# An audio encoder on one core: experts' sums in small pieces, the second half's importance earlier in its round, other filling of the last convolution rounds

## The chip, the cores and the metric

One core of one Trainium2 chip runs the whole program. The metric is the device time of one execution in microseconds (us). The engines are PE (matrix products; PEld loads its weights), DVE (vector), ACT (functions by table), POOL (GpSimd) and SP, which here only issues transfers. Each engine takes its instructions strictly in the order in which they are written; between engines there are counting semaphores.

## The reference

64 clips of 10240 samples. In short, with all shapes:

```python
h = relu(cnorm(conv(x, w0, b0, 5, 3)))      # (64, 128, 2048); cnorm: over the 128 channels
h = relu(cnorm(conv(h, w1, b1, 4, 2)))      # (64, 128, 512)
h = relu(cnorm(conv(h, w2, b2, 2, 1)))      # (64, 128, 256)
h = relu(cnorm(conv(h, w3, b3, 2, 1)))      # (64, 128, 128)
f = transpose(h)                            # (64, 128 steps, 128)
z = gelu(gelu(f @ mlp_w1 + mlp_b1) @ mlp_w2 + mlp_b2)      # 128 -> 512 -> 512
imp = sigmoid(z @ mlp_w3 + mlp_b3) + 1e-5
imp = imp / sum(imp over steps) * 64
cs = cumsum(imp); p = max(cs[:, :, None] - arange(64), 0)  # pooling weights: differences of p
h = relu(cnorm(wmat^T f))                   # (64, 128, 64): 128 steps pooled to 64
h = h + attention(layernorm(h), Wq, Wk, Wv) # softmax over 128 rows, width 64
# then two layers of routed experts on layernorm(h), one route per clip:
#   h = relu(mean over the one shared expert + Wr[l, route] h + h), and the residual
```

## The kernel before, in words

Clips go in groups of four (GS = 4), 16 groups (NG = 16). Five stages overlap.

**Convolution rounds.** Round g (0 to 18) does conv1 of group g, conv2 of group g-1 and conv3 of group g-2. PE first does conv1, then the `variances` of the round before (L986, all squared tiles of that round against a selector, one result for all), then the `bcast`s (L997), which spread the inverse roots RS over the 128 rows of a bank, one per tile, then conv3 and conv2 (L961, twelve products a tile). Between variances and bcasts stands a chain over three engines: DVE `vs` L809 and four reciprocals L818, ACT the square root L632 (with a table load ahead of it and one behind it, as GELU has another table), DVE four steps to RS (L825 to L836). Behind a bcast: DVE `normalise` (L769), ACT `relu` (L602), DVE `split` (L788, L790) into a high and a low part, POOL the borders (L509), and then PE may begin conv3 or conv2 of that data. Behind a convolution ACT's `centre` writes the sum and its square (L581, L583), which the next variances wait for.

**Filling.** Rounds 16 (NG), 17 (NG+1) and 18 have no conv1. To have work there the engines' programs are generators: `pull(ahead_steps, n)` takes the next n steps of the importance network and writes them at that place. The numbers n, written out by hand for PE, ACT (`gelu_ahead` is one step) and DVE, set the order of this stretch.

**Importance network (MLP).** A step of PE is three products of 128x512 (L1363). The first layer's 128-row chunk has one step, the second layer's four. A group takes 20 steps, in the order of MLP_ORDER, then four products for the logits (L1376); four first-layer steps of group 0 stand ahead of all. Behind each chunk: GELU on ACT (L1275), and for the first layer a split on DVE (L1319, L1321). A GELU frees the bank for a later chunk, and of the first four each also waits for the split of the one before, as they share a buffer. The second layer of a group waits until all four chunks are split (`z_low`).

**Experts' sums.** After the convolutions SP loads the expert matrices (`wx`, 128 x 2 x 16 x 129) and the shared one (`wsh`). POOL adds wsh to all of wx, one instruction for each layer (L1246, 2064 elements a partition), and the identity to the matrices in a third (L1249, 4096 elements). SP's fetches of one expert per clip (L1458) wait for `tail_summed` and for the last logits.

**Importance of a half.** 32 clips at a time: DVE `importance_add` (two memsets, a sum L1129 over the logit rows that SP has carried out), ACT `importance_sigmoid` (L1135, with a table load), DVE `importance_cumulate` (five small steps to the running sum cs, L1144 to L1152), PE `importance_turn` (L1160, two small transposes), ACT `importance_out` (L1167). The first half's lies in the MLP; the second's in round 0 of the tail.

**Tail.** Rounds k = -2 to 8, two groups in each of four parts (front: pooling; first: the norm and queries, keys, values; second: softmax and residual; experts). The order in a round is written out per engine; the steps of rounds -2 and -1 are mixed into the end of the MLP (PRIMED). PE's importance_turn stands at the end of round 0; behind it stand the scores of round 1 (L1764).

Of the kernel before, what the change touches and what calls it, by code (L numbers as in the profile page):

```python
# [291 lines left out]

TAIL_LOADS = 9


# [108 lines left out]
def convolutions(nc, a, sb, s, bank):  # L404
# [122 lines left out]
    def scalar(act, ahead_steps):  # L527
# [90 lines left out]
        def step(g, par):  # L618
# [30 lines left out]
            elif g == NG:  # L649
                order = [gelu_ahead] * 3 + relus[:5] + [gelu_ahead] + relus[5:] + centres + [gelu_ahead]  # L650
            elif g == NG + 1:
                order = [gelu_ahead] * 2 + relus[:2] + [gelu_ahead] * 2 + relus[2:] + centres + [gelu_ahead]
            else:
                order = relus
            for work in order:
# [215 lines left out]
    def tensor(pe, ahead_steps):  # L871
# [131 lines left out]
        def step(g, par):  # L1003
# [28 lines left out]
            if g >= NG:  # L1032
                pull(ahead_steps, 2)
            if has(g, "batch"):
                variances(g - 1, 1 - par)
            if g >= NG:
                pull(ahead_steps, 10)
            if conv1_on:
# [11 lines left out]
            elif conv1_on:  # L1050
                pull(ahead_steps, 2)
                conv3(g, {2: spread_next, 10: spread_next})
                pull(ahead_steps, 1)
                conv2(g, 0, {})
                pull(ahead_steps, 1)
                conv2(g, 1, {})
            elif g == NG:
                for pieces in (0, 1, 1, 1, 1):
                    spread_next()
                    pull(ahead_steps, pieces)  # L1060
                conv3(g, {4: spread_next, 8: spread_next})
                pull(ahead_steps, 2)
                conv2(g, 0, {})
                conv2(g, 1, {})
            elif g == NG + 1:
                for pieces in (0, 3, 3):
                    spread_next()
                    pull(ahead_steps, pieces)
                conv3(g, {})
# [122 lines left out]
def importance_mlp(nc, a, sb, s, bank):  # L1192
# [49 lines left out]
    def gpsimd(pool):  # L1242
        pool.wait_ge(tail_loaded, 16 * TAIL_LOADS)
        for part in range(2):
            shared_part = wsh[:, part, :].unsqueeze(1).broadcast_to([P, NE, EW])
            nc.gpsimd.tensor_tensor(wx[:, part], wx[:, part], shared_part, ALU.add).then_inc(tail_summed, 1)  # L1246
        pool.wait_ge(tail_summed, 2)
        mats = wx[:, :, :, 0:P].rearrange("p l e h -> p (l e) h")
        nc.gpsimd.tensor_tensor(mats, mats, ident[:, :].unsqueeze(1).broadcast_to([P, 2 * NE, P]), ALU.add)\  # L1249
            .then_inc(tail_summed, 1)  # L1250
        pool.wait_ge(imp_in, 32)
        pool.wait_ge(half.ready, 2)
        for q in range(SLOTS):
            pooling_weights(nc, pool, sb, s.wm_ahead, q * 3, wm_ready, q)
# [164 lines left out]
def pool_attend_experts(nc, a, sb, s, bank, out):  # L1419
# [29 lines left out]
    def sync(sp):  # L1449
        sp.wait_ge(tail_summed, 3)  # L1450
        sp.wait_ge(s.logit_sums, NG)
# [53 lines left out]
    def scalar(act):  # L1505
# [47 lines left out]
        for k in rounds:  # L1553
# [6 lines left out]
            for q in groups(k, "first"):  # L1560
                first(q)
                yield
            for q in groups(k, "experts"):
                hidden0(q)
                yield
# [15 lines left out]
            if k == 0:  # L1581
                importance_sigmoid(nc, act, half, sb)
                importance_out(nc, act, half, sb, bank[W:2 * W])

    def vector(dve):
# [79 lines left out]
        for k in rounds:  # L1665
# [3 lines left out]
            for q in groups(k, "front"):  # L1669
                features(q)  # L1670
                yield
            for q in groups(k, "first"):
                moments_first(q)
                yield
# [6 lines left out]
            if k == 0:  # L1681
                importance_add(nc, dve, half, sb, s)
            for q in groups(k, "second"):
# [14 lines left out]
            for q in groups(k, "first"):  # L1698
                values(q)
                yield  # L1700
            if k == 0:
                importance_cumulate(nc, dve, half, sb)

# [289 lines left out]
```

## Time and profile before

| | us |
|---|---|
| median of 3 runs (1205.25 to 1208.02) | 1205.38 |
| the profiled execution | 1204.8 |
| its span | 1203.0 |
| PE busy | 1080.7 (90%) |
| DVE busy | 801.0 (67%) |
| ACT busy | 625.0 (52%) |
| POOL busy | 306.4 (25%) |

The profiled execution's own time is 1.8 us over its span, and 0.6 us under the median. The chain that ended last lies on PE for 67% of the span and on DVE for 21%. Where PE idles the granted clock (PEclk, a share of full speed) may fall too; both are read by stretch.

### The profile page before, as it was taken

The page shows a single profiled execution, that of the slowest core. Times are in us where ns is not written, and L with a number is a line of the kernel's source. Part 1 is how long each engine was busy: PE and PEld are TensorE (multiplying, and loading weights), DVE is VectorE, ACT ScalarE, POOL GpSimd, SP SyncE. Part 2 cuts the span into 40 slices and gives each one's busy share as a digit, 9 for nine tenths or more (in the row PEclk, how much of TensorE's full clock was granted, in tenths as well). Part 3 has the DMA queues.
Part 4 walks back from the last instruction along what each step waited for, and adds up shares of the span by engine and source line. Part 5 has one row for each costly group of instructions (what it writes and reads, how often), then busy time and mean ns, then how long its engine had stood idle before and what let it go on. Part 6 is the DMA issues. An engine that isn't in the chain of part 4 may idle for free.

```text
span 1203.0 us, 16284 instructions
## 1 busy us (share of the span) xinstructions
PE 1080.7 (90%) x5159; PEld 814.9 (68%) x5178; DVE 801.0 (67%) x1786; ACT 625.0 (52%) x1163; POOL 306.4 (25%) x758
## 2 busy tenths in 40 slices
PE   5754999999999999999999987885999999499897
PEld 4643677777777777777677665664777777378686
DVE  5996367667766677667766786646334563789983
ACT  2433455566656665566656665542334333366565
POOL 1454221222122221212222210005000522446641
PEclk9556999999999999999999999997999999889998
DMA  3453111101111211101111100011000000211222
GB/s 127 136 170 115 37 28 28 37 22 28 25 37 28 71 28 28 31 25 28 28 37 28 28 1 1 0 51 42 1 1 1 1 2 1 71 37 54 77 63 59
DMA packets 46356, 48.44 MB, mean 40 GB/s; under 512 B 14811, under 2 KB 43518, under 8 KB 43646
## 3 DMA queue, kind: packets, MB, share of 16 engines
q1 hardware_dynamic: 40626, 29.96, 8.0%
q0 software_dynamic: 5120, 17.31, 6.0%
q8 instruction: 42, 0.69, 0.3%
q14 instruction: 44, 0.36, 0.1%
q10 hardware_dynamic: 524, 0.12, 0.0%
HBM read 25.14 MB, written 13.63 MB: 32 GB/s over the span
## 4 chain that ended last, share of the span: by engine, by line
PE 67%; DVE 21%; ACT 5%; issue 4%; DMA 1%; POOL 1%; ACTq 0%; another core or an unknown queue 0%; DVEq 0%; POOLq 0%
PE bank L937 26%; PE bank L1363 16%; PE bank L961 11%; PE bank L919 5%; DVE Xa L1651 3%; PE bank L986 3%; DVE A L759 2%; PE bank L997 2%; DVE st L1589 2%; DVE ps L728 2%; PE bank L1376 1%; DVE A L1319 1%; DVE red L715 1%; DVE mv L1593 1%; DVE rr L827 1%
## 5 line engine op out<-in xcount | busy, mean ns | idle before, releaser
L937 PE MATMUL bank<-A,wc 128*128 128x512 f32 x1536 | 413.7, 406 | 0.0
L937 PEld LDWEIGHTS bank<-A,wc 128*128 128x128 f32 x1536 | 292.4, 190 | 74.1 <-ACT sq L583 11.7
L759 DVE SCALAR_TENSOR_TENSOR A<-bank,A 128x512 fp32r<-128x512 f32 x256 | 171.7, 682 | 139.5 <-ACT A L570 139.2
L570 ACT ACTIVATE A<-bank 128x512 fp32r<-128x512 f32 x256 | 149.8, 599 | 133.0 <-PE bank L919 128.5
L1363 PE MATMUL bank<-A,R 128*128 128x512 f32 x768 | 189.2, 400 | 19.8 <-DVE A L1321 15.2
L1363 PEld LDWEIGHTS bank<-A,R 128*128 128x128 f32 x768 | 146.5, 192 | 52.0 <-DVE A L1321 12.5
L961 PE MATMUL bank<-A,wc 128*128 128x512 f32 x576 | 155.5, 409 | 1.4 <-DVE A L790 1.4
L581 ACT ACTIVATE Y<-bank,bc 128x512 f32<-128x512 f32 x112 | 77.0, 688 | 123.4 <-PE bank L937 88.3
L919 PE MATMUL bank<-R,W 128*128 128x512 f32 x256 | 107.3, 422 | 33.0 <-DMA R<-scratch 25.3
L961 PEld LDWEIGHTS bank<-A,wc 128*128 128x128 f32 x576 | 109.6, 190 | 26.6 <-DVE A L790 2.3
L1275 ACT ACTIVATE Y<-bank,cols 128x512 f32<-128x512 f32 x64 | 44.0, 688 | 137.3 <-PE bank L1363 137.1
L1319 DVE CAST A<-sq 128x512 fp32r<-128x512 f32 x64 | 40.9, 639 | 111.7 <-ACT sq L1275 111.6
L487 POOL DMA_DIRECT2D R<-scratch x64 | 34.0, 531 | 296.3 <-PE bank L919 291.5
L769 DVE TENSOR_TENSOR N<-bank,Y 128x512 f32<-128x512 f32 x112 | 76.8, 688 | 25.0 <-PE bank L997 23.6
L919 PEld LDWEIGHTS bank<-R,W 128*128 128x128 f32 x256 | 48.9, 192 | 61.6 <-issue 28.0
L602 ACT ACTIVATE AF<-N,cols 128x512 f32<-128x512 f32 x96 | 78.1, 849 | 13.8 <-DVE N L769 13.8
L583 ACT ACTIVATE sq<-bank,bc 128x512 f32<-128x512 f32 x112 | 76.2, 680 | 0.0
L509 POOL CAST A<-A 128x2 fp32r<-128x2 f32 (+1 forms) x96 | 19.6, 204 | 221.5 <-DVE A L790 221.5
L1483 POOL TENSOR_TENSOR sd<-sd,power 128x4 f32<-128x4 f32 (+1 forms) x48 | 43.8, 917 | 104.4 <-DVE sd L1596 102.2
L790 DVE TENSOR_TENSOR A<-AF,A 128x512 fp32r<-128x512 f32 x96 | 66.6, 694 | 3.3
L818 DVE RECIPROCAL iv<-vs 128x128 f32<-128x128 f32 x72 | 64.7, 927 | 0.1
L1275 ACT ACTIVATE sq<-bank,cols 128x512 f32<-128x512 f32 x64 | 43.9, 689 | 25.8 <-PE bank L1363 23.4
(160 smaller groups left out, 1440.1 us busy)
## 6 DMA issues: line engine op xcount, KB each, us to landing
scratch<-S SPq DMA_DIRECT2D x44, 256.0 KB, 2.2
R<-scratch POOLq DMA_DIRECT2D x64, 176.0 KB, 3.3
GW<-wx SPq DMA_DIRECT2D x64, 129.0 KB, 2.2
R<-scratch POOLq DMA_DIRECT2D x64, 88.0 KB, 3.6
xs<-in_xpad SPq DMA_DIRECT2D x1, 2562.5 KB, 9.8
wx<-in_wr SPq DMA_DIRECT2D x1, 2064.0 KB
out<-O SPq DMA_DIRECT2D x16, 128.0 KB, 2.1
wraw<-in_wconv SPq DMA_DIRECT2D x1, 1024.0 KB, 5.0
```

Source lines behind the costliest of these rows:

```text
L570: nc.scalar.activation(A0[:, slot, 0, r, 1:T1 + 1], P0[r % 2][:, :], ACT.Relu).then_inc(h0_high, 1)
L581: nc.scalar.activation(sums_of(par, tile), src[:, :], ACT.Identity, bias=bias)
L583: nc.scalar.activation(squares_of(par, tile), src[:, :], ACT.Square, bias=bias).then_inc(y_done, 1)
L602: nc.scalar.activation(dst, src, ACT.Relu, scale=cols[:, CG + level - 1:CG + level], bias=cols[:, CN + level - 1:CN + level]).then_inc(rel ...
L759: nc.vector.scalar_tensor_tensor(A0[:, slot, 1, r, 1:T1 + 1], P0[r % 2][:, :], 0.0, A0[:, slot, 0, r, 1:T1 + 1].bitcast(F32), ALU.max, ALU ...
L769: nc.vector.tensor_tensor(N[:, slot, :], RB[norms_par(g, par, n)][:, :], sums_of(1 - par, tile), ALU.mult)\
L790: nc.vector.tensor_tensor(lo, src, hi.bitcast(F32), ALU.subtract).then_inc(al_done, 1)
L919: nc.tensor.matmul(P0[r % 2][:, :], W0[:, :], R[:, slot, :].rearrange("p (e r q) -> p r e q", e=2 * CHUNKS, r=4)[:, r], start=True, stop=T ...
L937: mm = nc.tensor.matmul(CONV[s % 2][:, :], wc1[:, w, tap, :], A0[:, s % 2, x, r, o:o + T1], start=(n == 0), stop=(n == 23))
L961: mm = nc.tensor.matmul(dst[:, :], wc23[:, wp, first + tap, :], buf[:, x, psi, cl, o:o + w], start=(n == 0), stop=(n == 11))
L1275: nc.scalar.activation(dst, bank[z_bank(n)][:, :], ACT.Gelu, bias=cols[:, b:b + 1]).then_inc(z_gelu, 1)
L1363: mm = nc.tensor.matmul(bank[z_bank(n)][:, :], lhs, rhs, start=(kc == 0 and at == 0), stop=(kc == depth - 1 and at == 2))
```

## The change

Five edits.

1. POOL first adds the identity to the two shared matrices (256 elements a partition), and then adds the shared part to wx in eight pieces of four experts (516 elements a partition). SP waits for nine counts instead of three.
2. In the tail's round 0 DVE's importance_add goes ahead of the first moments, importance_cumulate goes from the round's end to behind the first layer norm, and ACT's sigmoid from the round's end to ahead of the experts' and the probabilities' copies. PE's turn and ACT's csT copies stay.
3. In round 15 PE pulls its last two steps one convolution later each.
4. In rounds 16 to 18 PE pulls 0+15, 2+14 and 2+14 steps around the variances instead of 2+10 each time, and fewer between the bcasts and convolutions.
5. ACT pulls three GELUs ahead of the relus in rounds 17 and 18 (before: two, and none).

```diff
+SUMMED = 4
...
             elif g == NG + 1:
-                order = [gelu_ahead] * 2 + relus[:2] + [gelu_ahead] * 2 + relus[2:] + centres + [gelu_ahead]
+                order = [gelu_ahead] * 3 + relus[:2] + [gelu_ahead] + relus[2:] + centres + [gelu_ahead]
             else:
-                order = relus
+                order = [gelu_ahead] * 3 + relus
...
             if g >= NG:
-                pull(ahead_steps, 2)
+                pull(ahead_steps, 0 if g == NG else 2)
             if has(g, "batch"):
                 variances(g - 1, 1 - par)
             if g >= NG:
-                pull(ahead_steps, 10)
+                pull(ahead_steps, 15 if g == NG else 14)
...
                 conv3(g, {2: spread_next, 10: spread_next})
-                pull(ahead_steps, 1)
                 conv2(g, 0, {})
                 pull(ahead_steps, 1)
                 conv2(g, 1, {})
+                pull(ahead_steps, 1)
...
                 conv3(g, {4: spread_next, 8: spread_next})
-                pull(ahead_steps, 2)
+                pull(ahead_steps, 1)
...
             elif g == NG + 1:
-                for pieces in (0, 3, 3):
+                for pieces in (0, 2, 2):
...
         pool.wait_ge(tail_loaded, 16 * TAIL_LOADS)
+        mats = wsh[:, :, 0:P]
+        nc.gpsimd.tensor_tensor(mats, mats, ident[:, :].unsqueeze(1).broadcast_to([P, 2, P]), ALU.add)\
+            .then_inc(tail_summed, 1)
+        pool.wait_ge(tail_summed, 1)
         for part in range(2):
-            shared_part = wsh[:, part, :].unsqueeze(1).broadcast_to([P, NE, EW])
-            nc.gpsimd.tensor_tensor(wx[:, part], wx[:, part], shared_part, ALU.add).then_inc(tail_summed, 1)
-        pool.wait_ge(tail_summed, 2)
-        mats = wx[:, :, :, 0:P].rearrange("p l e h -> p (l e) h")
-        nc.gpsimd.tensor_tensor(mats, mats, ident[:, :].unsqueeze(1).broadcast_to([P, 2 * NE, P]), ALU.add)\
-            .then_inc(tail_summed, 1)
+            shared_part = wsh[:, part, :].unsqueeze(1).broadcast_to([P, SUMMED, EW])
+            for e in range(0, NE, SUMMED):
+                some = wx[:, part, e:e + SUMMED, :]
+                nc.gpsimd.tensor_tensor(some, some, shared_part, ALU.add).then_inc(tail_summed, 1)
...
-        sp.wait_ge(tail_summed, 3)
+        sp.wait_ge(tail_summed, 1 + 2 * NE // SUMMED)
...
             for q in groups(k, "first"):
                 first(q)
                 yield
+            if k == 0:
+                importance_sigmoid(nc, act, half, sb)
...
             if k == 0:
-                importance_sigmoid(nc, act, half, sb)
                 importance_out(nc, act, half, sb, bank[W:2 * W])
...
             for q in groups(k, "front"):
                 features(q)
                 yield
+            if k == 0:
+                importance_add(nc, dve, half, sb, s)
...
                 layer_norm(0, H0, q)
                 yield
             if k == 0:
-                importance_add(nc, dve, half, sb, s)
+                importance_cumulate(nc, dve, half, sb)
...
                 values(q)
                 yield
-            if k == 0:
-                importance_cumulate(nc, dve, half, sb)
```

PE in the round 18 before, from the variances on (L1363 a step's products, `Fp` or `wc` in them the first layer, `R` the second; L1376 logits; L997 the only bcast of the round):

```order
L986 MATMUL bank<-sq,selV 32x512 [waits vs_done,y_done]
L1363 MATMUL bank<-A,R 128x512 x6
L1363 MATMUL bank<-A,R 128x512 [waits z_gelu,z_low]
L1363 MATMUL bank<-A,R 128x512 x11
L1376 MATMUL bank<-Y,cols 1x512 [waits logit_rows,z_gelu]
...
L1363 MATMUL bank<-A,R 128x512 [waits z_gelu]
L1363 MATMUL bank<-A,R 128x512 x5
L997 MATMUL bank<-RS,selB 128x512 [waits n_done,parts_done]
L1363 MATMUL bank<-A,R 128x512 x6
```

The same place of the changed kernel (L1366, L1379 and L998 are the same lines, shifted):

```order
L987 MATMUL bank<-sq,selV 32x512 [waits vs_done,y_done]
L1366 MATMUL bank<-A,R 128x512 x6
L1379 MATMUL bank<-Y,cols 1x512 [waits logit_rows,z_gelu]
...
L1366 MATMUL bank<-A,R 128x512 [waits z_gelu]
L1366 MATMUL bank<-A,R 128x512 x11
L1366 MATMUL bank<-wc,W 128x512 [waits z_gelu]
L1366 MATMUL bank<-wc,W 128x512 x2
L1366 MATMUL bank<-wc,W 128x512 [waits z_gelu]
L1366 MATMUL bank<-wc,W 128x512 x2
L1366 MATMUL bank<-A,R 128x512 [waits z_gelu]
L1366 MATMUL bank<-A,R 128x512 x11
L998 MATMUL bank<-RS,selB 128x512 [waits n_done,parts_done]
```

Between the variances and the bcast there are now 14 steps instead of 10.

PE before, from conv2's first tile of round 15 to the variances of round 16:

```order
L1363 MATMUL bank<-Fp,W 128x512 [waits z_gelu]
L1363 MATMUL bank<-Fp,W 128x512 x2
L961 MATMUL bank<-A,wc 128x512 [waits y_done,al_done]
...
L1363 MATMUL bank<-Fp,W 128x512 [waits z_gelu]
L1363 MATMUL bank<-Fp,W 128x512 x2
L961 MATMUL bank<-A,wc 128x512 [waits y_done,al_done]
...
L1363 MATMUL bank<-A,R 128x512 [waits z_gelu,z_low,w2_low]
L1363 MATMUL bank<-A,R 128x512 x5
L986 MATMUL bank<-sq,selV 32x512 [waits vs_done,y_done]
```

The same place of the changed kernel:

```order
L962 MATMUL bank<-A,wc 128x512 [waits y_done,al_done]
...
L1366 MATMUL bank<-Fp,W 128x512 [waits z_gelu]
L1366 MATMUL bank<-Fp,W 128x512 x2
L962 MATMUL bank<-A,wc 128x512 [waits y_done,al_done]
...
L1366 MATMUL bank<-Fp,W 128x512 [waits z_gelu]
L1366 MATMUL bank<-Fp,W 128x512 x2
L987 MATMUL bank<-sq,selV 32x512 [waits vs_done,y_done]
L1366 MATMUL bank<-A,R 128x512 [waits z_gelu,z_low,w2_low]
```

Each of the two tiles now stands ahead of the step that it followed, and the second layer stands behind the variances.

DVE before, in the tail's round 0, around the second half's first sum (Xa the first layer norm, prob_sums the residual's begin):

```order
L1651 TENSOR_SCALAR Xa<-H,mv,sd 128x64 x3
L1125 MEMSET ones 32x128
L1126 MEMSET cs 32x1
L1129 TENSOR_REDUCE impn<-LG 32x128 [waits logits_in1,logits_in0]
L1639 RECIPROCAL prob_sums<-bank 128x4 [waits attended]
```

The two places of the changed kernel (FT the pooling's features, st the first moments):

```order
L1606 COPY FT<-bank 128x512 [waits pooled,f_turned] x2
L1126 MEMSET ones 32x128
L1127 MEMSET cs 32x1
L1130 TENSOR_REDUCE impn<-LG 32x128 [waits logits_in1,logits_in0]
L1593 BN_STATS st<-H 128x6 [waits h0_ready]
...
L1655 TENSOR_SCALAR Xa<-H,mv,sd 128x64 x3
L1145 TENSOR_SCALAR impn<-imp 32x128 [waits imp_steps1]
L1147 TENSOR_REDUCE isum<-impn 32x1 [waits imp_steps1]
L1149 RECIPROCAL isum<-isum 32x1 [waits imp_steps1]
L1151 TENSOR_SCALAR imp<-impn,isum 32x128 [waits imp_steps1]
L1153 SCALAR_TENSOR_TENSOR cs<-ones,imp 32x128 [waits imp_steps1]
L1643 RECIPROCAL prob_sums<-bank 128x4 [waits attended]
```

The whole chain now stands ahead of the residual; before, its last five stood behind all of the round's work.

## Rows read from the trace of the kernel before

**Rows 1.** The windows view: busy us (x instructions) by engine, PEclk, DMA share, GB/s

```profile
120.00:717.00 597.00, 590.81 (x2546) 429.14 (x2560) 407.08 (x660) 354.56 (x573) 123.86 (x540) 1.00 0.12 30
717.00:803.00 86.00, 68.94 (x280) 47.90 (x284) 56.55 (x96) 46.20 (x64) 4.74 (x20) 0.94 0.00 1
799.00:801.00 2.00, 2.00 (x6) 1.51 (x6) 0.69 (x1) 1.25 (x2) 0.00 (x0) 0.50 0.00 0
823.70:842.00 18.30, 6.23 (x23) 4.02 (x23) 13.03 (x5) 1.37 (x2) 10.94 (x2) 0.63 0.00 0
1040.50:1051.20 10.70, 0.00 (x0) 0.00 (x0) 10.39 (x34) 0.89 (x2) 9.35 (x11) 0.69 0.35 100
```

**Rows 2.** The timeline of PE: start, us, line, operands, count [idle before <-releaser]

```profile
720.28 1.55 PE L1363 MATMUL bank<-Fp,W 128*128 128x512 f32 x3 [3.33 <-ACT sq L1275]
...
732.27 1.63 PE L1363 MATMUL bank<-A,R 128*128 128x512 f32 x6 [3.17 <-DVE A L1321]
733.83 1.92 PE L986 MATMUL bank<-sq,selV 128*32 128x512 f32 x14
...
744.63 0.38 PE L997 MATMUL bank<-RS,selB 128*128 128x512 bf16 x1 [1.87 <-DVE RS L836]
...
766.35 1.67 PE L1363 MATMUL bank<-Fp,W 128*128 128x512 f32 x6
...
773.83 0.38 PE L997 MATMUL bank<-RS,selB 128*128 128x512 bf16 x1 [3.06 <-DVE RS L836]
...
780.64 3.07 PE L961 MATMUL bank<-A,wc 128*128 128x512 f32 x12 [0.45 <-DVE A L790]
...
798.62 2.85 PE L1363 MATMUL bank<-A,R 128*128 128x512 f32 x6 [4.26 <-DVE RS L836]
```

**Rows 3.** The timeline of ACT, the second of the first four GELUs

```profile
723.55 0.69 ACT L1275 ACTIVATE sq<-bank,cols 128x512 f32<-128x512 f32 x1 [2.17 <-DVE A L1321]
```

**Rows 4.** The timeline of PE, three logits and the stall between

```profile
811.44 1.04 PE L1376 MATMUL bank<-Y,cols 128*1 128x512 f32 x8
...
818.06 5.66 PE L1363 MATMUL bank<-A,R 128*128 128x512 f32 x24
835.79 4.91 PE L1363 MATMUL bank<-A,R 128*128 128x512 f32 x12 [12.07 <-DVE A L1321]
840.63 1.04 PE L1376 MATMUL bank<-Y,cols 128*1 128x512 f32 x8
...
855.49 1.04 PE L1376 MATMUL bank<-Y,cols 128*1 128x512 f32 x8
```

**Rows 5.** The timeline of POOL, the experts' sums

```profile
817.58 8.61 POOL L1246 TENSOR_TENSOR wx<-wx,wsh 128x2064 f32<-128x2064 f32 x2 [36.48 <-DMA route<-in_route]
```

**Rows 6.** The timeline of DVE beside them

```profile
818.28 3.84 DVE L1319 CAST A<-sq 128x512 fp32r<-128x512 f32 x1 [1.93 <-ACT sq L1275]
822.15 4.59 DVE L1321 TENSOR_TENSOR A<-sq,A 128x512 fp32r<-128x512 f32 x1
```

**Rows 7.** The timeline of POOL in the tail, a sum of 512 elements

```profile
1045.30 1.08 POOL L1180 TENSOR_TENSOR steps_between<-cs_less_n 128x512 f32<-128x512 f32 x1
```

**Rows 8.** The timeline of PE in the tail, the second half turned

```profile
1051.26 0.42 PE L1160 MATMUL bank<-ident,cs 32*128 32x32 f32 x2 [10.80 <-DVE cs L1152]
```

**Rows 9.** The timeline of DVE in the tail, rounds 0 to 2

```profile
1036.89 1.04 DVE L1129 TENSOR_REDUCE impn<-LG 32x128 f32<-32x512 f32 x1
...
1050.24 0.97 DVE L1152 TENSOR_TENSOR_SCAN cs<-ones,imp 32x128 f32<-32x128 f32 x1
1054.14 0.69 DVE L1630 TENSOR_REDUCE mx<-bank 128x4 f32<-128x512 f32 x1 [2.94 <-PE bank L1764]
...
1059.61 0.60 DVE L1589 BATCH_NORM_STATS2 st<-H 128x6 f32<-128x64 f32 x4 [1.97 <-ACT H L1509]
...
1080.29 0.61 DVE L1589 BATCH_NORM_STATS2 st<-H 128x6 f32<-128x64 f32 x4 [0.70 <-ACT H L1509]
```

## The prediction

> **What bounds the kernel now.** I read the busy time by stretch first, then PE's timeline where a stretch has gaps, then the engines that end the gaps. From 120 to 717 us PE is busy 590.8 of 597 us at granted clock 1.00, so only stretches with gaps can give time back. There are three [rows 1]: 717 to 803 (68.9 of 86.0 busy, clock 0.94), 823.7 to 842 (6.2 of 18.3, clock 0.63) and 1040.5 to 1051.2 (nothing). Parts A, B and C below take them in this order. Behind 1051 DVE sets the pace: its first moments of two rounds stand 20.68 us apart (1059.61 to 1080.29), with 0.70 us idle before the second [rows 9]. What the clock costs is seen behind a gap: from 799 to 801 it is 0.50, the 1.2 GHz level [rows 1], and six products take 2.85 us [rows 2] where six in row 766.35 take 1.67.
>
> **Part A, the last convolution rounds (edits 3 to 5).** The gaps from 717 to 803 add to 17.1 us (86.0 less 68.94); six of them stand in [rows 2]: 3.33, 3.17, 1.87, 3.06, 0.45, 4.26. A step (three products) takes 0.7 us at full clock: 24 products take 5.66 [rows 4]. A convolution tile of twelve takes 2.9 (3.07 to the end of its last) [rows 2].
>
> Round 15 to 16. PE is free at 720.28 - 3.33 = 716.95. Conv2's first tile no longer stands behind the step that waits for GELU 0; its splits came out of DVE before that time, I assume, since it would otherwise have shown a wait of its own behind 720.28. So tile to 719.9, step at 720.3 (0.4 wait), second tile to 723.9. The last step waits for GELU 1, which starts at 723.55 and takes 0.69 [rows 3]: 0.4 wait, done at 724.9. Now GELUs 2 and 3 and the splits between them run in series (each waits for the split before it, as the 2.17 in rows 3 shows), with the two centres between: 0.69 for a GELU, 1.1 for a split, 1.3 for a centre. That puts the last centre at 727.4 (a new wait of 2.5 us), the variances, 1.92 long, to 729.3, and the last split to 729.4. Before, the second layer started at 732.27 with the variances still to come [rows 2]: gain 2.9 + 1.9 = 4.8.
>
> Round 16. From 729.4 thirteen steps take until about 738.5, the next three to 740.6, with 0.3 of waiting for a bank behind ACT's table loads. RS is ready at about 739.1: variances at 729.3, then the same chain as before, which took 744.6 - 735.8 = 8.9 us, and up to 1 us more where ACT's third GELU is late. So the bcast no longer waits; it goes at 740.6 with 3 steps more behind it than before at 744.63. Standing gain 4.0 + 3 x 0.7 = 6.1. From bcast to conv3 nothing is different.
>
> Round 17. Before, the bcast came 5.8 us after the third chunk's products (768.02 to 773.83 [rows 2]), of which 3.06 idle. Now ten steps, 7 us, cover these 5.8. New: the second layer's third chunk needs a bank that GELU 15 frees, behind the second table load (0.9 wait). The bcast goes at 769.7 with 6 more steps done: 4.1 + 4.2 = 8.3. Between bcast and conv3 there are 4 steps instead of 6, so conv3 waits for its split about 1.6 us instead of 0.45.
>
> Round 18. The same with 14 steps: the 4.26 goes, 0.9 comes. The bcast goes at 792.0 instead of about 798.5, with 8 more steps: 6.5 + 5.6 = 12.1. And the steps behind it run at full clock, which before cost 1.7 us (2.85 + 2.03 for twelve products, by 3.2). The next group's logits (before 811.44 [rows 4]) then stand at about 798.0: **13.4 us** earlier. ACT's three extra GELUs cost nothing: they are due work taken ahead of a relu that has nothing urgent behind it in round 18.
> Bounds: at the best all gaps and the slow clock go, 17.1 + 5 = 22, less the 4 to 5 us of waits that the tiles' own chain keeps: 16. At the worst each new wait (0.4, 0.4, 2.5, 0.3, 0.9, 1.6, 0.9, and the conv3 wait of 1.0 that stays) is half as long again and two more gaps bring the slow clock (1.6 each): 13.4 - 4 - 3 = 6.
>
> **Part B, the experts' sums (edit 1).** Each of the three long POOL instructions holds up DVE: the cast of 818.28 takes 3.84 us, the subtraction behind it 4.59, while POOL's first two run from 817.58 for 8.61 [rows 5, 6]. DVE gets in each time one of POOL's ends, and only then. PE waits 12.07 for these splits and then runs at the low clock [rows 4]; logits to logits is 840.63 - 811.44 = 29.2 instead of the 14.9 of the next period. The stall costs 14.3 us in all.
> Now POOL works 8 x 516 + 256 elements instead of 8224. At 1.08 us for 512 [rows 7] that is 8 x 1.08 + 0.54 = 9.2 us instead of 17.1. An instruction of DVE waits at most for one piece, 1.1 us. DVE's splits normally end 3.2 us before PE wants them (two pairs of 1.1 from 818.28, so 820.5; PE wanted them at 835.79 - 12.07 = 823.7 [rows 4, 6]). Also the burst moves: it starts 19 us after round 18's bcast (798.6 to 817.58), so at 811, and the logits now stand at 798.0 and 812.9. The pair that PE waits for comes 6.8 us behind the logits, at 819.7, when the burst (to 820.2, or 821 with DVE's turns) is nearly over. I take 0.4 us of remaining stall: gain **13.9 us**. Bounds: 14.3 (none left), and 6: all four instructions of a badly placed double pair wait for the whole burst, 9.2 - 3.2 = 6 of stall and 2 of low clock.
> The Trainium skill ("SBUF — State Buffer", section "Who interferes with whom") says that DVE and GpSimd share a port pair, that "Whoever issues first gets the shared pair for the whole instruction", and that the issue order decides who blocks. By it the wait per DVE instruction is one POOL piece only if DVE's instruction counts as issued before the next piece; the two rows agree with that reading for long pieces (4.2 us each), and no row shows it for pieces of 1.1 us. If POOL's next piece won each time, the sum would be by the lower bound above.
>
> **Part C, the second half's importance (edit 2).** PE waits 10.80 us until 1051.26 for cs [rows 8], behind all of DVE's round 0 [rows 9]. Now DVE computes cs about 12 us sooner, at about 1039.7 by the old clock, before PE has finished its own round (1040.5, then about 1 later). But DVE itself is the pace here, and its work is the same, so not 10.8 but only DVE's own idle time comes back. Its idle before the scores (2.94) goes wholly, as the scores are done 5 us ahead. The 1.97 before the moments becomes the usual 0.70: 1.27, and the two small idles between (0.4) go. importance_add fills 0.7 us that DVE idles at its new place. The scan takes 0.97 beside POOL's weights and would be about 0.4 off them. That makes 2.94 + 1.27 + 0.4 + 0.7 + 0.5 = 5.8; against it, the sum (1.04) may wait for the last logit rows on their way, up to 0.6, and the next maxima stand beside POOL, 0.35. I take **5.0 us**. What it delays: ACT's PT copies by 1.9 us (table load 1.28 and the sigmoid), and PE's attend with them, into a gap that PE has anyway, as it waits for DVE's layer norm. Bounds: 5.8; and 2, if DVE waits at the cumulate for a late sigmoid and gives the 2.94 back. Below nothing only by the same wait longer than 5 us, for which ACT would have to be 6 us late.
>
> **Sum.** 13.4 + 13.9 + 5.0 = 32.3. Against the execution's own time, 1204.8 - 32.3 = **1172.5 us**. The median of before is 0.6 higher; I leave the forecast there.
>
> **Rivals.** (1) *The gaps of part A move instead of closing.* The chain over DVE, ACT, DVE, the table loads and the splits stays as long as it was, and PE's steps are only handed out otherwise; new waits at the banks and at conv3 are certain. For: my own list of new waits sums to 8 us. Against: the step counts cover 5.8 us with 7. Gain 7 instead of 13.4: 1179. (2) *Small pieces starve DVE.* Part B's lower bound, 6: 1180. Against it is the place of the burst. (3) *C gives nothing*, as DVE is the pace and something else of it is late: 1177. (4) *The other side:* PE now runs nearly without a pause from 700 to 1025. If the granted clock fell to the 1.2 GHz level under such load, each microsecond of work would cost one more; from 36 us of work on, the whole gain is gone. At 50 us: 1204.8 - 32.3 + 50 = 1222. Against it stand 597 us of nearly unbroken work at 1.00 [rows 1]; the clock was low only behind gaps. (5) *The change doesn't do what it says*: the steps land in the same waits and the time stays at 1205; each of the three gaps would have to come back in full.
>
> **How the numbers follow.** Forecast 0.72 (1168.5 to 1177 by itself), rival 1: 0.11, rival 2: 0.07, rival 3: 0.06, rival 4: 0.02, rival 5: 0.02. The range 1167 to 1181 takes in the first three rivals and, downward, part A's best end. Within 0.3% (3.6 us, about what a measurement of this kernel can tell from no change) only rival 5 ends: 0.02; slower rival 4: 0.02; faster the rest, 0.96.
>
> **What would show it.** A: between 717 and 795 no gap before a bcast over 0.5 us, and new ones of 2.5 before the variances of round 16 and 1.6 before round 17's conv3; the third logits at about 798. B: no wait of PE for a split over 1 us near 820, DVE's casts there 1 to 1.6 us long, POOL's last piece ending about 9 to 10 us after its first starts. C: PE's turn of cs without a wait, DVE going from its values to the next maxima without idling, first moments of rounds 1 and 2 still 20.7 apart. Wrong would be: a gap before a bcast of over 2 us, casts that last as long as the whole burst, a DVE wait at cumulate, or a clock under 1.00 where PE doesn't pause.

## The result and the profile after

| | before | after |
|---|---|---|
| median of 4 runs each, one chip | 1205.59 us (1205.25 to 1208.02) | 1175.86 us (1174.83 to 1176.26) |
| the profiled execution | 1204.8 | 1175.61 |
| its span | 1203.0 | 1173.8 |
| PE, DVE busy | 1080.7, 801.0 | 1079.3, 788.9 |

The ratio is 0.9748, with a 95% interval of 0.9731 to 0.9765: 29.7 us less. The forecast was 1172.5, so the median lies 3.4 us over it. Of the 32.3 us that it promised, 29.7 came by the medians and 29.2 between the two profiled spans.

The windows view of after (columns as in [rows 1]):

```profile
717.00:803.00 86.00, 77.71 (x329) 51.94 (x332) 60.94 (x104) 49.73 (x69) 5.38 (x22) 0.98 0.01 1
728.50:730.00 1.50, 1.47 (x8) 0.36 (x11) 0.38 (x2) 0.69 (x1) 0.00 (x0) 0.58 0.02 5
730.00:732.00 2.00, 2.00 (x11) 0.26 (x4) 0.74 (x2) 0.00 (x0) 0.00 (x0) 0.50 0.00 0
...
815.00:833.00 18.00, 18.00 (x87) 12.93 (x86) 9.03 (x10) 6.55 (x10) 10.56 (x8) 1.00 0.01 2
```

From 717 to 803 PE now idles 8.3 us instead of 17.1. Where POOL's sums stand beside it (815 to 833) it has no idle time at all, at granted clock 1.00; before, the stall was 12 us long there [rows 4]. PE's timeline from 717 to 835, as in [rows 2] (the rows with a wait, one bcast without, and the third and fourth logits):

```profile
721.36 0.96 PE L1366 MATMUL bank<-Fp,W 128*128 128x512 f32 x3 [0.51 <-ACT sq L1278]
725.38 0.97 PE L1366 MATMUL bank<-Fp,W 128*128 128x512 f32 x3 [0.24 <-ACT sq L1278]
728.53 3.48 PE L987 MATMUL bank<-sq,selV 128*32 128x512 f32 x14 [2.18 <-ACT sq L584]
741.14 2.34 PE L1366 MATMUL bank<-A,R 128*128 128x512 f32 x9 [0.65 <-ACT Y L1278]
743.55 0.38 PE L998 MATMUL bank<-RS,selB 128*128 128x512 bf16 x1
...
748.42 1.21 PE L962 MATMUL bank<-A,wc 128*128 128x512 f32 x4 [0.98 <-DVE A L791]
769.94 3.04 PE L1366 MATMUL bank<-A,R 128*128 128x512 f32 x12 [0.94 <-ACT Y L1278]
...
777.96 3.07 PE L962 MATMUL bank<-A,wc 128*128 128x512 f32 x12 [1.52 <-DVE A L791]
792.68 9.22 PE L1366 MATMUL bank<-A,R 128*128 128x512 f32 x36 [0.99 <-ACT Y L1278]
...
801.83 1.04 PE L1379 MATMUL bank<-Y,cols 128*1 128x512 f32 x8
816.81 1.04 PE L1379 MATMUL bank<-Y,cols 128*1 128x512 f32 x8
```

None of the bcasts waits any more. The third logits come at 801.83 instead of 811.44, and the fourth 14.98 us behind them instead of 29.19. This execution reached the first of these steps 1.09 us later than before (712.13 to 713.22), in a stretch that the change doesn't touch; a second profile of the same kernel has it at 712.30. So part A is read from the first step to the third logits: 99.31 before, 88.61 after (88.58 in the second profile). After's number is steady: the five profiles with edits 3 to 5 and nothing else changed in the stretch show 88.45 to 88.62. Before's isn't. The kernels of parts B and C alone (below) have before's code there and take 102.71 and 101.58 from the first step to the third logits. So part A gains 10.7 us against the profile from which the prediction was worked out, and 13.0 or 14.1 against the two others.

POOL's and DVE's timelines beside the sums, as in [rows 5, 6]:

```profile
814.18 0.73 POOL L1246 TENSOR_TENSOR wsh<-wsh,ident 128x256 f32<-128x256 f32 x1 [35.77 <-DMA route<-in_route]
814.99 10.57 POOL L1253 TENSOR_TENSOR wx<-wx,wsh 128x516 f32<-128x516 f32 x8
...
819.50 0.43 DVE L1322 CAST A<-sq 128x512 fp32r<-128x512 f32 x1 [7.54 <-ACT sq L1278]
819.97 1.58 DVE L1324 TENSOR_TENSOR A<-sq,A 128x512 fp32r<-128x512 f32 x1
821.47 1.42 DVE L1322 CAST A<-sq 128x512 fp32r<-128x512 f32 x1
...
824.42 1.42 DVE L1322 CAST A<-sq 128x512 fp32r<-128x512 f32 x1
825.88 0.69 DVE L1324 TENSOR_TENSOR A<-sq,A 128x512 fp32r<-128x512 f32 x1
```

The first cast beside the burst still takes 0.43 us; each of the next four instructions waits for one piece (1.4 to 1.6 us), and the one behind the burst's end is short again (0.69). And DVE in the tail, as in [rows 9]: the running sum, the maxima of rounds 0 and 1, and the first moments of rounds 1 and 2:

```profile
1003.26 0.69 DVE L1634 TENSOR_REDUCE mx<-bank 128x4 f32<-128x512 f32 x1 [17.72 <-PE bank L1768]
...
1014.50 0.42 DVE L1153 TENSOR_TENSOR_SCAN cs<-ones,imp 32x128 f32<-32x128 f32 x1
1025.89 0.68 DVE L1634 TENSOR_REDUCE mx<-bank 128x4 f32<-128x512 f32 x1
1030.45 0.60 DVE L1593 BATCH_NORM_STATS2 st<-H 128x6 f32<-128x64 f32 x4 [1.34 <-ACT H L1512]
...
1051.13 0.61 DVE L1593 BATCH_NORM_STATS2 st<-H 128x6 f32<-128x64 f32 x4 [0.71 <-ACT H L1512]
```

The maxima of round 0 stand at 1027.10 in before. From there to round 1's first moments it was 32.51 us (1059.61) and is now 27.19: part C gives 5.3. The sum closes: -1.1 (the late start) + 10.7 + 14.2 + 5.3 = 29.1, against 29.2 between the spans.

### The profile page after: what moved, and what is told of

Its sections match the earlier page's. It is cut to its first block, busy times and chain, and to the rows that moved or that the text cites. A ratio compares the mean times of both kernels' runs of the same rounds, so it can differ in the third digit from the quotient of the medians.

```text
span 1173.8 us, 16290 instructions
## 1 busy us (share of the span) xinstructions
PE 1079.3 (92%) x5159; PEld 812.3 (69%) x5178; DVE 788.9 (67%) x1786; ACT 624.5 (53%) x1163; POOL 300.6 (26%) x764
## 4 chain that ended last, share of the span: by engine, by line
PE 67%; DVE 20%; ACT 5%; issue 4%; DMA 1%; POOL 1%; another core or an unknown queue 1%; ACTq 0%; DVEq 0%; POOLq 0%
PE bank L938 26%; PE bank L1366 16%; PE bank L962 11%; PE bank L920 5%; DVE Xa L1655 3%; PE bank L987 3%; DVE A L760 2%; PE bank L998 2%; DVE st L1593 2%; DVE ps L729 2%; PE bank L1379 1%; DVE red L716 1%; DVE mv L1597 1%; DVE rr L828 1%; ACT A L571 1%
## 5 line engine op out<-in xcount | busy, mean ns | idle before, releaser
L1366 PE MATMUL bank<-A,R 128*128 128x512 f32 x768 | 185.6, 395 | 3.1 <-ACT Y L1278 2.6
L1366 PEld LDWEIGHTS bank<-A,R 128*128 128x128 f32 x768 | 143.5, 188 | 40.1 <-ACT Y L1278 4.7
L1322 DVE CAST A<-sq 128x512 fp32r<-128x512 f32 x64 | 31.6, 493 | 96.3 <-ACT sq L1278 96.1
```

Of the source, the lines that this page charges most:

```text
L1366: mm = nc.tensor.matmul(bank[z_bank(n)][:, :], lhs, rhs, start=(kc == 0 and at == 0), stop=(kc == depth - 1 and at == 2))
```

## The experiments

Four runs take the change apart. Before gave 1207.16 us (1205.77 to 1210.43) beside them.

**Part A alone** (edits 3 to 5; the sums and the importance as before).

```diff
-                pull(ahead_steps, 10)
+                pull(ahead_steps, 15 if g == NG else 14)
...
             elif g == NG + 1:
-                for pieces in (0, 3, 3):
+                for pieces in (0, 2, 2):
```

> The kernel before with edits 3 to 5 alone (order and number of the network's steps on PE, GELUs on ACT). My theory: the third logits come 10.7 us earlier, as in the changed kernel once the 1.1 us that it already lagged at round 15's end is taken off. The long sums then fall at another phase: they begin 2.6 us ahead of the fourth logits instead of 6.1 behind the third, the cast that waits comes when the second of them runs and the subtraction behind it waits for the third to end, at 831.3 where PE wants the splits at 829.1 and gets them at 835.3. So a stall of 6.2 and 2 of low clock, 8.2, instead of 14.3. Total 1205.6 - 10.7 - 6.1 = 1188.8. Rival (parts are independent, the sums cost 14.3 wherever they fall): 1205.6 - 10.7 = 1194.9.

Measured: 1190.25 us (1188.57 to 1192.41), ratio 0.9853 (0.9828 to 0.9878), 16.9 us less. PE's, POOL's and DVE's timelines:

```profile
802.16 1.04 PE L1376 MATMUL bank<-Y,cols 128*1 128x512 f32 x8
817.14 1.04 PE L1376 MATMUL bank<-Y,cols 128*1 128x512 f32 x8
835.10 4.48 PE L1363 MATMUL bank<-A,R 128*128 128x512 f32 x12 [5.81 <-DVE A L1321]
839.51 1.04 PE L1376 MATMUL bank<-Y,cols 128*1 128x512 f32 x8
...
814.49 8.46 POOL L1246 TENSOR_TENSOR wx<-wx,wsh 128x2064 f32<-128x2064 f32 x2 [35.72 <-DMA route<-in_route]
823.02 8.29 POOL L1249 TENSOR_TENSOR wx<-wx,ident 128x4096 f32<-128x4096 f32 x1
...
823.27 8.59 DVE L1321 TENSOR_TENSOR A<-sq,A 128x512 fp32r<-128x512 f32 x1
```

The same three long instructions now cost a wait of 5.8 us instead of 12.07. POOL begins them when the tail's loads have landed (the wait of 35.72 us in its row), and PE's logits have moved forward against that: from the third logits to POOL's start it was 817.58 - 811.44 = 6.1 us [rows 4, 5] and is 12.3 now, so the splits that meet the long instructions are those that PE wants later. The stalled period is 839.51 - 817.14 = 22.4 instead of 29.2. By the traces part A brings 10.7 by its own stretch (88.62 here, against 99.31) and 6.8 of part B's gain, 17.5 together. The interval of the times, 14.7 to 20.8 us less, is too wide to tell this from the 19.8 that the 13.0 of the other profile would give with the same 6.8.

**Part B alone** (edit 1).

```diff
-        sp.wait_ge(tail_summed, 3)
+        sp.wait_ge(tail_summed, 1 + 2 * NE // SUMMED)
```

> The kernel before with edit 1 alone (small sums on POOL). Theory: the burst begins 6.1 us behind the third logits, in the middle of the pair that PE waits for. Each DVE instruction waits for one piece, about 1.47 us from start to start, so the four end at about 824.2 where PE wants them at 823.7: 0.5 us of stall instead of 14.3. Total 1191.8. Rival (small pieces only help because the burst fell well in the changed kernel; at this phase they starve DVE for the whole burst): 6 us of stall and 2 of low clock, 1199.

Measured: 1191.86 us (1190.93 to 1196.37), ratio 0.9868, 15.3 us less. Here the eight pieces begin at 822.38, and beside them stand the very splits that PE wants next:

```profile
822.38 11.21 POOL L1253 TENSOR_TENSOR wx<-wx,wsh 128x516 f32<-128x516 f32 x8
...
823.09 0.78 DVE L1322 CAST A<-sq 128x512 fp32r<-128x512 f32 x1 [1.93 <-ACT sq L1278]
823.90 1.57 DVE L1324 TENSOR_TENSOR A<-sq,A 128x512 fp32r<-128x512 f32 x1
...
826.86 1.58 DVE L1324 TENSOR_TENSOR A<-sq,A 128x512 fp32r<-128x512 f32 x1
```

That is before's place, 6.1 us behind the logits of 816.26, where the long sums cost 14.3. Yet PE has no wait and the period is 831.42 - 816.26 = 15.2 us. DVE isn't starved: it gets in at every end of a piece. The margin is thin, though. The four instructions end at 828.44, and PE wants them 12.3 us behind the logits, as in before, so at 828.5. Rival 2 of the prediction falls, and not by the burst's new place, on which the prediction had leaned: it falls at the old one too.

This profile, and that of part C alone below, also show how much the granted clock varies over the same code. In all three profiles PE waits 3.17 us before the first second-layer step of round 16. In before full clock followed: 1.63 us for six products and 1.92 for the variances [rows 2]. Here the six products take 2.90 us and the variances 3.28. With part C alone the variances take 3.45 (PE's timeline of that run):

```profile
731.97 1.73 PE L1363 MATMUL bank<-A,R 128*128 128x512 f32 x6 [3.17 <-DVE A L1321]
733.63 3.45 PE L986 MATMUL bank<-sq,selV 128*32 128x512 f32 x14
```

The granted clock from 734 to 736 is 1.00 in before and 0.50 in both of these.

**Part C alone** (edit 2).

```diff
+            if k == 0:
+                importance_add(nc, dve, half, sb, s)
             for q in groups(k, "first"):
                 moments_first(q)
```

> The kernel before with edit 2 alone (second half's importance). Theory: DVE is the pace of the tail, so only its own idle time comes back, 5.4 us as between the two traces: 1200.2. Rival (PE's wait of 10.8 for the running sum was the price): 1194.8. Other rival (its gain hangs on the two other parts): 1205.

Measured: 1201.08 us (1200.18 to 1202.64), ratio 0.9948 (0.9932 to 0.9964), 6.1 us less. The trace is exacter than the times: from the maxima of round 0 (1029.21) to the first moments of round 1 (1056.39) it is 27.18 us, as in after, so 5.3 again. PE's wait of 10.8 us before its turn is gone, but only these 5.3 us of it come back as time. The second maxima stand at 1051.85 directly behind DVE's values: DVE is the pace.

The three singles give 16.9 + 15.3 + 6.1 = 38.3, the whole 29.7. About 7 of the 8.6 between is the part of the stall that A and B both remove.

**The changed kernel with the three long sums** (edit 1 undone, all else as after).

```diff
-SUMMED = 4
...
+            nc.gpsimd.tensor_tensor(wx[:, part], wx[:, part], shared_part, ALU.add).then_inc(tail_summed, 1)
...
-                some = wx[:, part, e:e + SUMMED, :]
-                nc.gpsimd.tensor_tensor(some, some, shared_part, ALU.add).then_inc(tail_summed, 1)
```

> The changed kernel with the three long sums of before. Theory: as they begin 2.6 us ahead of the fourth logits, PE's stall is 6.2 and the low clock costs 2: 1175.9 + 8.2 = 1184.1. Rival (the size of the sums costs the same at any phase): 1175.9 + 14.3 = 1190.2.

Measured: 1183.96 us (1182.85 to 1184.9), ratio 0.9808. That is 8.1 us over after's median, which was taken beside other executions of before; by the two ratios it is 7.2. The wait is 5.81 us once more and the period 838.23 - 816.01 = 22.2, again 7.2 over after's 14.98. So edit 1 is worth 7 to 8 us once A is there, and 15 by itself.

Four more runs ask for the size of a piece, edit 3, and the low clock. Before gave 1205.98 us (1200.97 to 1207.36) beside them.

**The changed kernel once more**, as their reference.

> The changed kernel once more, beside the next three on the same chip: 0.975 of the kernel before, and in its trace again a lag or lead of up to 1 us by the end of round 15, which is not the change's. If the third logits stand 10.7 us ahead of before's once the start of the first network step is taken off, the size of part A is settled.

Measured: 1175.59 us (1172.94 to 1175.82), and the same long variances: `727.61`, 3.54 us, behind a wait of 2.18.

**A whole layer in a piece.** The sum of wsh and the identity stays, but wx is summed in two pieces of 2064 elements, not eight of 516.

```diff
-SUMMED = 4
+SUMMED = 16
```

> The changed kernel with the eight pieces put together to two of 2064 elements; the identity is still added to the shared matrices alone, so POOL works 9.2 us as before. Theory (what pays is the shorter burst that is over before the pair that PE waits for): DVE's first cast waits till 823.5, the four splits end at 827.9 where PE wants them at 829.1, no stall, the time of the changed kernel within 1 us. Rival (what pays is that the pieces are small): a DVE instruction waits 4 us instead of 1, and a stall of 3 us or more with 1.5 of low clock, so 4.5 slower than the changed kernel.

Measured: 1175.43 us (1172.96 to 1177.16), ratio 0.9751 (0.9721 to 0.9782): no difference. POOL's and DVE's timelines:

```profile
813.29 8.46 POOL L1253 TENSOR_TENSOR wx<-wx,wsh 128x2064 f32<-128x2064 f32 x2
...
817.85 4.19 DVE L1322 CAST A<-sq 128x512 fp32r<-128x512 f32 x1 [7.54 <-ACT sq L1278]
```

One cast waits 3.8 us for the second piece, and that is all: the burst is over. At this place what paid in edit 1 is that POOL's 8.29 us for the identity became 0.73, so that its work takes 9.2 us and not 16.8; that it comes in small pieces adds nothing. Whether the pieces are needed at before's place wasn't tried.

**Edit 3 undone** (round 15's two steps ahead of conv2's tiles again).

```diff
+                pull(ahead_steps, 1)
                 conv2(g, 0, {})
                 pull(ahead_steps, 1)
                 conv2(g, 1, {})
-                pull(ahead_steps, 1)
```

> The changed kernel with edit 3 undone: the network's last two steps of round 15 stand ahead of their convolution tiles again. Theory: PE waits 3.3 us for GELU 0 and runs at the low clock behind it, the last centre ends 3.1 us later, but the variances then run at full clock (1.9 instead of 3.5), so 1.5 to 3 us slower than the changed kernel. Rival (the splits z_low bound the place, not the tiles): same time.

Measured: 1177.86 us (1176.28 to 1178.79), ratio 0.9775 (0.9748 to 0.9801): 2.3 us over the reference, whose own interval overlaps. The trace has 89.84 us from the first step to the third logits instead of 88.6, so 1.2. PE's timeline there:

```profile
719.87 1.65 PE L1366 MATMUL bank<-Fp,W 128*128 128x512 f32 x3 [3.33 <-ACT sq L1278]
721.32 3.73 PE L962 MATMUL bank<-A,wc 128*128 128x512 f32 x12
...
729.92 1.92 PE L987 MATMUL bank<-sq,selV 128*32 128x512 f32 x14 [1.36 <-ACT sq L584]
```

Edit 3 trades one gap of 3.33 us and one of 1.36 for one of 2.18 and two small ones. That is 1.8 us of idle less (4.69 against 2.93). The slow clock only changes its victim: here the step and the tile behind the 3.33 run long (3.73 us where a tile elsewhere takes 3.07) and the variances take 1.92.

Edit 5 undone by itself wasn't tried. By the code alone, ACT's relu of round 18 would then stand ahead of GELUs that PE's fourteen steps wait for, and that relu itself waits for the bcast behind these steps: a circle. So edit 5 looks like a condition of edit 4; no run shows it.

**Idle products against the low clock.** Ten products into a bank that is written anew before anything reads it, in round 16 ahead of the variances' wait, and three ahead of PE's last turns.

```diff
         def variances(g, par):
...
+            if g == NG - 1:
+                pe.wait_ge(n_done, norms_before(NG))
+                for i in range(10):
+                    nc.tensor.matmul(RB[0][:, :], selB[:, 0, :], RS[:, :], start=True, stop=True)
...
+            if k == ROUNDS:
+                for i in range(3):
+                    nc.tensor.matmul(bank[4][:, 0:3 * P], wattn[:, 0, :], wattn[:, :, :].rearrange("p a n -> p (a n)"),
+                                     start=True, stop=True)
```

> The changed kernel with idle work on PE at two places: ten bcast products into a free bank ahead of round 16's variances, and three products of 128x384 of constants into a free bank ahead of the last tail round's first turns; the results are used by nothing. Theory (the variances took 3.48 instead of 1.92 as the clock fell behind the pause): they take 1.9 to 2.0, the granted clock there stays 1.00, 1.5 us gained; at the end the 3.03 of L1793 becomes 1.8 and the experts behind it run at full clock, another 2 us. In all 1172.5 where the changed kernel has 1175.9. Rival (the variances are long for another reason, as their squares come late or their weights load anew): they stay 3.5 and the time stays.

Measured: 1171.99 us (1171.34 to 1172.33), ratio 0.9722 (0.9697 to 0.9748), 3.6 us under the reference. PE's timeline at both places, and a row of the windows view:

```profile
726.22 2.33 PE L984 MATMUL bank<-RS,selB 128*128 128x512 bf16 x10
728.57 1.92 PE L991 MATMUL bank<-sq,selV 128*32 128x512 f32 x14
730.91 3.00 PE L1370 MATMUL bank<-A,R 128*128 128x512 f32 x12 [0.43 <-issue]
...
1157.93 1.98 PE L1797 MATMUL bank<-XT,wi 64*128 64x256 f32 x8
...
1160.00:1163.00 3.00, 2.30 (x18) 2.11 (x19) 0.00 (x0) 2.33 (x8) 0.00 (x0) 1.00 0.00 0
```

The tail's end in after, PE's timeline and a window:

```profile
1154.26 2.14 PE L1811 MATMUL bank<-wo,HF 128*128 128x64 f32 x16 [0.34 <-ACT HF L1552]
1157.81 0.44 PE L1739 MATMUL bank<-ident,Xa 128*128 128x128 f32 x2 [1.41 <-DVE Xa L1655]
...
1159.26 3.03 PE L1793 MATMUL bank<-XT,wi 64*128 64x256 f32 x8
...
1161.00:1164.00 3.00, 2.64 (x11) 1.92 (x10) 0.00 (x0) 1.26 (x2) 0.00 (x0) 0.50 0.02 5
```

The granted clock stays at 1.00 in both places, where after has a gap of 2.18 us in the one and of 1.41 in the other. The variances take 1.92 us instead of 3.48, and the first step to the third logits 87.44 instead of 88.6: 1.2. In the tail's end XT's eight products take 1.98 instead of 3.03, and from the output product to the span's end it is 17.1 us (1153.11 to 1170.2) instead of 19.5 (1154.26 to 1173.8): 2.4. Together the 3.6 that were measured. This version beats both kernels.

**POOL beside DVE in the tail.** The last runs ask whether the tail's pace can be had cheaper. In round 1, as in most rounds, DVE's second layer norm takes 4.16 us, and the first 1.88, for the same eight instructions; beside the second POOL computes pooling weights. On top of the idle products, POOL's weights of one of the next round's two groups, or of both, go ahead to behind an inverse root.

```diff
-            for q in groups(k, "front"):
+            for q in groups(k, "front")[1:]:
                 if q >= S:
                     weights(q)
...
+            for q in groups(k + 1, "front")[:1]:
+                if q >= S:
+                    weights(q)
             for q in groups(k, "second"):
                 with_bias(q)
```

> The changed kernel with ten idle products ahead of round 16's variances and three idle products ahead of the last turns of PE, once more, beside the two kernels below. All theories: 1172, 3.6 us under the changed kernel alone.

> On top of the idle products: in the tail's rounds the pooling weights of the next round's first group are computed by POOL behind the first inverse root of the round before, not beside the second layer norm of DVE. Theory (DVE is the pace of the tail's rounds, and its Xa of the second layer norm takes 4.15 us instead of 1.87 because POOL works on weights beside it): half of POOL's work there is gone, Xa takes about 3 us, some 1 us a round less over 6 rounds, less up to 0.5 a round where the moved group now stands beside another Xa: 1166 to 1169. Rival (POOL's work is not what stretches Xa): no change, 1172.

> The same with both groups' weights moved behind the first inverse root. Theory: Xa of the second layer norm falls to 1.9 us, 2.3 us a round less; but the bias row and the next inverse root queue on POOL behind 7.5 us of weights, and DVE waits about 3.3 us a round for them: a net loss of about 1 us a round, 1178. Rival (POOL isn't what stretches Xa): the wait alone shows, above 1185, or no change at 1172 if POOL isn't waited for.

Measured, five executions each, with before at 1206.12 us: the idle products 1172.68 us (1171.94 to 1173.29), ratio 0.973; one group moved 1173.51 (1172.72 to 1174.4), 0.9741; both moved 1172.12 (1171.71 to 1172.33), 0.9726. All three are the same within their intervals. DVE's two layer norms of one round, first with the idle products alone:

```profile
1033.59 1.88 DVE L1659 TENSOR_SCALAR Xa<-H,mv,sd 128x64 f32<-128x64 f32 x8
1041.75 4.16 DVE L1659 TENSOR_SCALAR Xa<-H,mv,sd 128x64 f32<-128x64 f32 x8
```

one group moved:

```profile
1034.18 2.98 DVE L1662 TENSOR_SCALAR Xa<-H,mv,sd 128x64 f32<-128x64 f32 x8
1043.28 3.36 DVE L1662 TENSOR_SCALAR Xa<-H,mv,sd 128x64 f32<-128x64 f32 x8
```

both moved:

```profile
1032.48 2.98 DVE L1659 TENSOR_SCALAR Xa<-H,mv,sd 128x64 f32<-128x64 f32 x8
1043.22 1.96 DVE L1659 TENSOR_SCALAR Xa<-H,mv,sd 128x64 f32<-128x64 f32 x8 [1.23 <-POOL sd L1490]
```

The mechanism of the theory holds: the second layer norm falls from 4.16 to 3.36 and 1.96 as POOL's weights leave it. Its gain doesn't. What is taken off one layer norm stands on the other (6.04 us for both, then 6.34), or comes back as a wait for POOL (4.94 and 1.23). Between first moments a round took 20.67, then 20.64, then 20.90 us. The forecasts of 1166 to 1169 and of 1178 both missed: I had priced the stretch at the new place at up to 0.5 us, and it is 1.1, and the wait at 3.3, and it is 1.2.

## Why the prediction was right, and where it missed

The time was inside the range and 3.4 us over the forecast. Two of the three parts came out near their size and one was too large.

**Part A: right in its mechanism, its third logits 2.7 us too early** (13.4, measured 10.7 against the profile it was worked out from). By its own steps, with after's 1.09 us of late start taken off:

| | predicted | measured |
|---|---|---|
| wait for round 16's last centre | 2.5 us, to 727.4 | 2.18 us, to 727.4 |
| variances of round 16 end | 729.3 | 730.9 |
| first bcast, round 16 | 740.6 | 742.5 |
| first bcast, round 17 | 769.7 | 772.0 |
| wait before round 17's conv3 | 1.6 | 1.52 |
| bank waits behind the table loads, rounds 17, 18 | 0.9, 0.9 | 0.94, 0.99 |
| third logits | 798.0 | 800.7 |

The failing step is "the variances, 1.92 long, to 729.3": I took their length from a row of before at full clock [rows 2]. In after they stand behind gaps of 0.51, 0.24 and 2.18 us, the granted clock is 0.58 and then 0.50 there, the 1.2 GHz level, and they took 3.48. The row was a weak source even for before: in the profiles of parts B and C alone, with the same code and the same wait, these variances took 3.28 and 3.45. The prediction priced such a loss (1.6 us a gap) in its bounds and left it out of its sum. The run with idle products shows it: with the clock kept at 1.00 the variances take 1.92 again, though it gains 1.2 rather than 1.6 since 0.43 us of issue time comes behind them. The remaining 1.2 us stand in small terms: a bank wait of 0.65 where I said 0.3, and some 0.8 us spread over the steps up to the third logits, for which no run has a cause. The gain of 13.4 also rests on where it is counted from. Against the two other profiles of before's order the same 88.6 us are a gain of 13.0 and 14.1; that 13.4 lies between them is luck, as the prediction saw neither.

**Part B: right** (13.9, measured 14.2). No residual stall, where I took 0.4. The burst came 3 us later than worked (814.18, not 811) and the fourth logits 4 (816.81, not 812.9), so its place against them was near: it began 2.6 us ahead of the fourth logits where I had 1.9, and ended 8.8 behind them (825.56) where I had 7.3. Of the four split instructions that PE waits for only one was stretched (824.42). So after by itself doesn't tell whether the small pieces or the place kept the stall away. Part B alone does: the pieces are enough at the old place, though by 0.1 us. The burst took 11.4 us where I said 9 to 10, since POOL waits in turn for DVE's instructions between its pieces: the eight pieces take 10.57 us, and the same elements in two pieces 8.46. The lower bound of 6 is refuted by the run of part B alone. The Trainium skill ("SBUF — State Buffer", section "Who interferes with whom") has the holder keep the shared ports for a whole instruction; the traces agree for both sizes, 4.19 us for a cast beside a piece of 2064 elements and 1.42 beside one of 516. In these rows POOL's next piece never won against a waiting DVE. What the prediction didn't see is the overlap: A takes 6.8 us of this stall by itself, and with A there half the burst's length would do, in two pieces as in eight.

**Part C: right** (5.0, measured 5.3). PE's turn has no wait, DVE goes from its values to the maxima without idling, and rounds 1 and 2 are 20.68 apart as before. The idle time before round 1's moments is 1.34 us, not the usual 0.70; for that the scan cost 0.42, as said. Of PE's wait of 10.8 us, 1.45 and 2.14 became waits for DVE's second layer norm. PE's attend waits 1.57 us for ACT's PT copies, the delay of 1.9 that was to fall into a gap. From 1013 to 1018 PE now runs at granted clock 0.50, which the prediction didn't have; it costs nothing, as DVE has no wait from there until 1030.

**The rivals.** Waits did move in part A, but only as listed: 0.51 + 0.24 + 2.18 + 0.65 + 0.98 + 0.94 + 1.52 + 0.99 = 8.0 us, and the list in the prediction adds to 8.0 too. Rival 1's gain of 7 us is 3.7 under what was measured, the forecast's 13.4 is 2.7 over it. Rivals 2, 3 and 5 are refuted by the three single parts, and rival 4 (the clock falls under unbroken load) by the 18 us of full occupation at clock 1.00 from 815 to 833.

## What to carry to other kernels

When an order is changed by hand, carry the clock along with the waits: the length of a product is read from a row of the same clock. Behind a gap of the size of those read here (2.2 to 4.3 us) full clock was the exception, so the low one belongs in the sum and not only in the bounds. Read such a row in more than one profile, as the same code and the same gap gave either clock here. Where POOL and DVE work side by side, the price is a wait of one instruction of the other for each instruction; moving half of it from one busy place of DVE to another left it as large. Two edits against one stall don't add: part B was worth 15 us alone and 7 to 8 behind part A, so measure a change's parts from both ends before crediting them.

## What was unexpected of the hardware

The clock fell to 0.50 behind a gap of 2.18 us with two small ones ahead of it. The variances behind it took 3.46 to 3.54 us in all five profiles that have this gap. Behind before's gap of 3.17 us it fell in two profiles of three. So the length of the one gap doesn't tell, and the same code doesn't always give the same clock. The Trainium skill ("TensorE: Matmul & The Clock Gate", section "A second HAM failure mode: psum-queue depth-cycling") tells of short idles that come often and make the clock swing; no run here takes the two small gaps away alone, so none shows whether they count. Filling such a gap with ten idle products gave time back, 1.2 us in part A, and three 384-column ones 2.4 us at the tail's end.

DVE and POOL take turns evenly: beside pieces of 516 elements a cast of 0.42 us lasts 1.42 and a subtraction of 0.69 us 1.58. And the stretch in the tail was no smaller when half of POOL's weights moved from one of DVE's layer norms to the other: 4.16 - 1.88 = 2.3 us at one place, 1.1 and 1.5 at two. With all of them moved it was 1.1 and 0.1, and a wait of 1.2 us for POOL came in its place.
